# Matmuls of the identity placed ahead of TensorE jobs in the planned idle time of two attention stages

### What does this kernel compute?

```python
x = x + attn_latent(layernorm(x), ...)     # x: (2, 2048, 256) f32
x = x + ffn(layernorm(x), w_gate, w_up, w_down)
x = x + attn_rotary(layernorm(x), ...)
x = x + ffn(layernorm(x), w_gate, w_up, w_down)

def ffn(x, ...):
    h = silu(fp4_linear(x, w_gate)) * fp4_linear(x, w_up)   # both sides rounded to fp4 in blocks of 16
    return fp4_linear(h, w_down)

def attention(q, k, v):                    # both attentions, causal
    scores = where(causal, q @ k.T * scale, -inf)
    return softmax(scores) @ v
```

### What does the change do?

After the plan has run, a new step walks TensorE's jobs in planned order. Before a job that takes a bank, where the plan has TensorE idle for over 300 ns and busy for under 0.62 of the 3.4 us ahead of it, it books a number of filler matmuls: 0.85 of the planned time between the bank's release and the job's start, at 230 ns each, at least 1 and at most 44. On the chip a filler multiplies the 128x128 identity (bf16) with itself, repeated to 512 columns, into the very bank that the job then overwrites. It is issued after the wait for the bank and ahead of the waits for the job's data, so in every job the wait for the bank now comes first. Three planned durations of the start change too.

```diff
+WARM = 0.62
 ...
             if holds:
-                self.slot[key], self.prior[key] = where, self.filled[where]
+                prior = self.filled[where]
+                self.open_at[key] = self.done[self.freed_by[prior]] + 230 if prior else 0.0
+                self.slot[key], self.prior[key] = where, prior
 ...
+    def keep_warm(self, share, start=0.0, window=3400, column=230):
+        busy, free = [], start
+        for key in self.order:
+            if self.jobs[key][0] != "PE":
+                continue
+            begins, ends = self.starts[key], self.starts[key] + self.jobs[key][1]
+            if key in self.open_at:
+                at = max(free, self.open_at[key])
+                used = sum(max(0.0, min(e, begins) - max(b, begins - window)) for b, e in busy[-60:])
+                count = int(0.85 * (begins - at - 100) / column)
+                if used < share * window and begins - free > 300:
+                    count = min(max(count, 1), int(window * 3 / column))
+                    self.warm[key] = count
+                    busy.append((begins - count * column, begins))
+            busy.append((begins, ends))
+            free = ends
 ...
-    for name, ns in (("x0", 9500), ("wq", 4000), ...
+    for name, ns in (("x0", 5500), ("wq", 5000), ...
-        p.job(f"project{c}_PE", "PE", ("absorb", n), 1000, ...
+        p.job(f"project{c}_PE", "PE", ("absorb", n), (3400, 1000)[n], ...
 ...
+    for n, bank in enumerate(banks):
+        p.open_at[("scores", *bank)] = p.done[("exp", *banks[n - SCORE_BANKS])] + 230 if n >= SCORE_BANKS else 0.0
+    p.keep_warm(WARM, 2600.0)      # latent stage; the rotary stage: p.keep_warm(WARM)
 ...
                 def free_slot(op):
                     if schedule.prior[op] is not None:
                         wait_freed(pe, schedule.prior[op])
+                    keep_warm(op, slot(op))
                     return slot(op)
+
+                def keep_warm(op, out):
+                    for _ in range(schedule.warm.get(op, 0)):
+                        nc.tensor.matmul(out[:].rearrange("p (h n) -> p h n", h=GH), kept["ident16"][:],
+                                         kept["ident16"][:].unsqueeze(1).to_broadcast([P, GH, P]), start=True, stop=True)
 ...
                 def turn_x(op):
                     _, c, k = op
+                    out = free_slot(op)
                     pe.wait_ge(have_xn, c + 1)
-                    out = free_slot(op)
 ...
                 def scores(op):
+                    out = ps_s[number % SCORE_BANKS]
+                    wait(pe, probs_ready, number - SCORE_BANKS + 1)
+                    keep_warm(op, out)
                     if n < 2 and bank == 0:
                         pe.wait_ge(max_loaded[u % 2], 32 * (u // 2 + 1))
 ...
-                    wait(pe, probs_ready, number - SCORE_BANKS + 1)
-                    out = ps_s[number % SCORE_BANKS]
```

More of the change, by code:

```diff
@@ L137, in __init__ @@
         self.table, self.lands = {}, {}
+        self.open_at, self.warm = {}, {}
     def job(self, stream, engine, key, ns, follows=(), holds=False, frees=None, port=False, lands=0):
@@ L245, in earlier @@
         return [(kind, n, *more)] if n >= 0 else []
-    for name, ns in (("x0", 9500), ("wq", 4000), ("kv", 500), ("x1", 2000), ("masks", 1500), ("wo", 4500), ("x2", 2000), ("x3", 2000)):
+    for name, ns in (("x0", 5500), ("wq", 5000), ("kv", 500), ("x1", 2000), ("masks", 1500), ("wo", 4500), ("x2", 2000), ("x3", 2000)):
         p.job("in", "IN", ("in", name), ns)
@@ L279, in absorb @@
         c = 0
-        p.job(f"project{c}_PE", "PE", ("absorb", n), 1000, [("in", ("wq", "wo")[n])], holds=True)
+        p.job(f"project{c}_PE", "PE", ("absorb", n), (3400, 1000)[n], [("in", ("wq", "wo")[n])], holds=True)
         p.job(f"project{c}_ACT", "ACT", ("from", "absorb", n), 600, [("absorb", n)], frees=("absorb", n))
@@ L491, in plan_own @@
     p.finish = p.run(urgency, ("values",))
+    for n, bank in enumerate(banks):
+        p.open_at[("scores", *bank)] = p.done[("exp", *banks[n - SCORE_BANKS])] + 230 if n >= SCORE_BANKS else 0.0
+    p.keep_warm(WARM)
     return p
@@ L948, in piece @@
                         pe.wait_ge(keys_stacked[k], 16 * n_key_stacks)
-                    nc.tensor.matmul(free_slot(op)[:, 0:w], stacks.q[0:MROW, u % att.ring, row * P:(row + 1) * P],
+                    nc.tensor.matmul(out[:, 0:w], stacks.q[0:MROW, u % att.ring, row * P:(row + 1) * P],
                                      stacks.k[0:MROW, g % att.kv_groups, c * CH:c * CH + w], start=True, stop=True).then_inc(slot_filled, 1)
@@ L954, in turn @@
                     u = op[1]
+                    out = free_slot(op)
                     pe.wait_ge(row_max_ready, u + 1)
-                    nc.tensor.matmul(free_slot(op)[0:rows, 0:P], row_max[u % 2][:], ident[:], start=True, stop=True).then_inc(slot_filled, 1)
+                    nc.tensor.matmul(out[0:rows, 0:P], row_max[u % 2][:], ident[:], start=True, stop=True).then_inc(slot_filled, 1)
                 def turn_gu(op):
                     c, first = divmod(op[1], -(-GU_TILES // GH))
+                    out = free_slot(op)
                     pe.wait_ge(rounded, GU_PARTS)
-                    out = free_slot(op)
                     for i, t in enumerate(range(first * GH, min(GU_TILES, (first + 1) * GH))):
@@ L1512, in free_slot, with keep_warm @@
                         wait_freed(pe, schedule.prior[op])
+                    keep_warm(op, slot(op))
                     return slot(op)
+                def keep_warm(op, out):
+                    for _ in range(schedule.warm.get(op, 0)):
+                        nc.tensor.matmul(out[:].rearrange("p (h n) -> p h n", h=GH), ident16[:],
+                                         ident16[:].unsqueeze(1).to_broadcast([P, GH, P]), start=True, stop=True)
                 def turn_tables(op):
@@ L1605, in scores @@
                     scored[0] += 1
+                    wait(pe, probs_ready, number - SCORE_BANKS + 1)
+                    keep_warm(op, ps_s[number % SCORE_BANKS])
                     if n < 2 and bank == 0:
                         pe.wait_ge(max_loaded[u % 2], 32 * (u // 2 + 1))
-                    wait(pe, probs_ready, number - SCORE_BANKS + 1)
                     out = att.heads_of(ps_s[number % SCORE_BANKS][:])
```

### What did one profiled run look like?

How to read it: one execution, slowest core, us unless ns; L and a number is a source line. 1 busy time by engine, 2 the same in 40 slices (tenths; PEclk the granted TensorE clock), 3 DMA queues, 4 the chain that set the end, 5 groups by cost and what they waited for, 6 DMA issues and landing times.

```text
span 813.2 us, 12917 instructions; the slowest of 8 cores (805.9 to 813.2 us)
## 1 busy us (share of the span) xinstructions
PE 726.0 (89%) x3938; PEld 415.7 (51%) x3938; DVE 567.2 (70%) x1416; ACT 367.1 (45%) x763; POOL 280.4 (34%) x307
## 2 busy tenths in 40 slices
PE   4998987998999999999888898999788999999864
PEld 4445544554545445443666677777442233344543
DVE  2327577889899999600599999997639999824523
ACT  2432405541555556675133444454432057687611
POOL 4221005661676886767422334233310000002010
PEclk9996877995899999999999999999758599999966
DMA  8440071012000000000120000000100000000000
GB/s 233 101 113 21 7 178 31 2 38 69 1 2 2 15 2 16 2 15 1 43 35 1 1 2 1 0 1 2 26 1 15 0 1 2 9 9 21 14 14 6
DMA packets 22300, 21.47 MB, mean 26 GB/s; under 512 B 8634, under 2 KB 16828, under 8 KB 22204
## 3 DMA queue, kind: packets, MB, share of 16 engines
q1 hardware_dynamic: 21468, 19.07, 9.3%
q0 software_dynamic: 768, 1.57, 0.8%
HBM read 11.29 MB, written 0.62 MB: 15 GB/s over the span
## 4 chain that ended last, share of the span: by engine, by line
PE 25%; DVE 12%; issue 8%; ACT 4%; POOL 2%; DMA 0%; POOLq 0%; SPq 0%; ACTq 0%; DVEq 0%
PE rotary_ps_slot L1589 5%; PE rotary_ps_slot L1668 4%; PE rotary_ps_out L1629 4%; PE rotary_ps_slot L1685 3%; PE rotary_ps_scores L1611 3%; ACT rotary_probs L1719 3%; DVE rotary_h_work L2029 2%; DVE rotary_piece_max L1952 1%; DVE rotary_h_source L2050 1%; PE rotary_ps_slot L1555 1%; PE rotary_ps_slot L1543 1%; PE rotary_ps_slot L1648 1%; PE rotary_ps_slot L1644 1%; DVE rotary_tile_shift L2005 1%; PE rotary_ps_slot L1677 1%
## 5 line engine op out<-in xcount | busy, mean ns | idle before, releaser
L1131 ACT ACTIVATE latent_probs<-latent_ps_scores 128x512 f32<-128x512 f32 (+1 forms) x320 | 148.8, 547 | 156.7 <-PE latent_ps_scores L991 95.3
L1203 POOL TENSOR_TENSOR latent_both<-latent_probs 128x512 f32<-128x512 f32 (+2 forms) x144 | 156.9, 1113 | 84.3 <-ACT latent_probs L1131 83.6
L949 PE MATMUL latent_ps_slot<-latent_k_stack,latent_q_stack 96*128 96x512 f32 (+3 forms) x320 | 130.7, 462 | 11.4 <-DVE latent_piece_max L1267 7.8
L1263 DVE TENSOR_REDUCE latent_piece_max<-latent_ps_slot 128x1 f32<-128x512 f32 x192 | 119.1, 680 | 11.2 <-PE latent_ps_slot L949 10.7
L991 PE MATMUL latent_ps_scores<-latent_q_stack,latent_k_stack 98*128 98x512 f32 (+1 forms) x320 | 118.5, 417 | 2.2 <-ACT latent_probs L1131 2.0
L1719 ACT ACTIVATE rotary_probs<-rotary_ps_scores 128x512 f32<-128x512 f32 (+3 forms) x160 | 72.4, 553 | 68.5 <-PE rotary_ps_scores L1611 53.2
L949 PEld LDWEIGHTS latent_ps_slot<-latent_k_stack,latent_q_stack 96*128 96x128 f32 x320 | 65.1, 214 | 64.7 <-issue 58.5
L991 PEld LDWEIGHTS latent_ps_scores<-latent_q_stack,latent_k_stack 98*128 98x128 f32 x320 | 64.3, 203 | 25.3 <-ACT latent_probs L1131 12.0
L1589 PE MATMUL rotary_ps_slot<-rotary_k_stack,rotary_q_stack 96*128 96x512 bf16 x160 | 66.7, 462 | 6.4 <-DVE rotary_piece_max L1952 3.2
L1267 DVE CUSTOM_DVE_ANT_0 latent_ps_slot<-latent_ps_slot,future_q 128x128 f32<-128x128 f32 (+3 forms) x128 | 60.3, 511 | 15.1 <-PE latent_ps_slot L949 14.3
L1015 PE MATMUL latent_ps_out<-latent_probs,latent_v_tiles 128*32 128x512 f32 (+3 forms) x640 | 69.4, 552 | 0.4 <-ACT latent_probs L1131 0.4
(11 more groups left out here) (190 smaller groups left out, 1136.4 us busy)
## 6 DMA issues: line engine op xcount, KB each, us to landing
latent_q_stack<-w_gate_up_T_high SPq DMA_DIRECT2D x32, 128.0 KB, 2.5
x_tok<-in_x SPq DMA_DIRECT2D x4, 512.0 KB, 9.4
latent_q_stack<-w_gate_up_T_low SPq DMA_DIRECT2D x16, 128.0 KB, 2.6
latent_inverse_all<-latent_inverse SPq DMA_DIRECT2D x28, 64.0 KB, 1.9
latent_k_stack<-latent_k_part POOLq DMA_DIRECT2D x24, 64.0 KB, 2.4
raw_gu<-in_w_gu SPq DMA_DIRECT2D x1, 1408.0 KB, 10.3
latent_probs<-in_wqT_a SPq DMA_DIRECT2D x1, 1024.0 KB, 8.9
latent_probs<-in_wo_a SPq DMA_DIRECT2D x1, 1024.0 KB, 9.3
```

The source lines that it names most:

```text
L949: nc.tensor.matmul(free_slot(op)[:, 0:w], stacks.q[0:MROW, u % att.ring, row * P:(row + 1) * P], stacks.k[0:MROW, g % att.kv_groups, c * C ...
L1131: nc.scalar.activation(probs[:, s % att.probs_slots, bank, off:], ps_s[number % SCORE_BANKS][:, off:], ACT.Exp, scale=att.scale).then_inc( ...
L1203: nc.gpsimd.tensor_tensor(both[:, a % SUM_BUFFERS, bank, off:], probs[:, 2 * pair % att.probs_slots, bank, off:], probs[:, (2 * pair + 1) ...
L1263: nc.vector.reduce_max(piece_max[:, u, row, c:c + 1], scored, AX_X).then_inc(slot_read, 1)
```

### What were the times without the change?

| | |
|---|---|
| time, median of 3 runs | 814.09 us (812.97 to 815.25) |
| time of the profiled execution | 814.98 us |
| its span, slowest core (core 1) | 813.2 us (all cores 805.9 to 813.2) |
| mean granted TensorE clock | 0.893 on core 1 (0.893 to 0.900) |
| busy: TensorE / VectorE / ScalarE / GpSimd | 726.0 / 567.2 / 367.1 / 280.4 us |

### What did the forecast say?

The change pays only where TensorE runs at low clock and the end waits for it: 6, 3, 4 and 5 us make 18 us at best, less 5 us for fillers leaves 13 us, so 801 us, between 787 and 819 us.

### Faster or slower?

Faster: a run takes 1.6% less time than it did.

The kernel with the change takes 800.91 us (median; 800.22 to 802.81) against 814.13 us before, a ratio of 0.9841 with a 95% interval of 0.982 to 0.9863: 13.2 us less. The profiled execution took 800.22 us; its span is 798.4 us on the slowest core, now core 7, and the mean granted clock rose from 0.893 to 0.900 over the cores to 0.970 to 0.976. TensorE is busy for 733.3 us on that core, 7.3 more than before, although the 249 fillers of the plain banks alone hold 77.0 us (106 of 415 ns and 143 of 388 ns): the records of all other matmuls together became about 70 us shorter.

The account below looks back on a forecast made before the run.

Parts of the forecast that it names:

- VectorE paces the middle of the rotary attention, so the half clock is free there: Middle of 560 to 660 us: VectorE reads a piece in 679 ns, TensorE makes one in 507 ns; most half-clock time is free.
- The chain on either side of that middle gains 6 and 3 us, the tail 4 us: TensorE on the chain at half clock: 6 us recoverable at 585 to 612 us, 3 at 645 to 660, 4 in the tail.
- The latent stage gives 5 us, because VectorE is busy for 143 of 180 us: Latent stage, 60 to 240 us, clock at 0.68 to 0.87: 5 us counted, with VectorE busy 143 of 180 us.
- What stands against it are fillers that hold up ready work, 5 us: Fillers planned at full clock take about half a microsecond each in the slow stretch and delay ready work: 5 us taken off.

### Why was the prediction right in its total and wrong in its latent stage?

The main cause of the 13.2 us is that matmuls of the rotary stage that the end waits for run at full clock where they ran at half: the median over the cores fell from 102.6 to 96.8 us from the first rotary scores to the last piece, and from 50.1 to 44.5 us in the tail. With the fillers of the rotary stage alone the kernel took 804.7 us, a ratio of 0.9795 to runs of the kernel before beside it, with every latent stretch unchanged; without any filler, the rest of the change kept, it took 825.0 us, ratio 1.0095. The latent stage gave nothing net: what the clock gained there a re-planned start took back.

- *VectorE paces the middle of the rotary attention, so the half clock is free there.* Right. With the 44 fillers ahead of pieces left out the clock fell to 0.50 there, VectorE stayed busy for 24.0 of 24 us, and the stretch from the first scores to the last piece became only 1.4 us longer on three of the four cores read (3.7 us on the other), where all rotary fillers together had made it 5.3 us shorter. The Trainium skill, page "TensorE: Matmul & The Clock Gate", section "HAM oscillation — how this bites in real kernels", tells of waits for DMA that send TensorE back to half rate; the trace agrees that waits come before the half rate, but in that run they were short and for VectorE: 0.21 us before each of five pieces, ahead of the fall from a granted 1.00 to 0.50.
- *The chain on either side of that middle gains 6 and 3 us, the tail 4 us.* Right in kind, and in part by luck: medians over the cores give 4.5 us up to the first scores (18.6 to 14.1), 5.8 us from there to the last piece (102.6 to 96.8) and 5.6 us in the tail (50.1 to 44.5), 15.9 us against 13. Without any filler the last two took 100.8 and 50.0 us, so some 4 us and all of the tail's are the fillers' own. Of the first 4.5 us this is not shown: without any filler that stretch took 15.2 us (12.9 to 17.7 over the cores), and with the same fillers in it, in kernels whose latent stage was planned as before, it took 12 to 13 us on eight cores and 19.4 to 19.5 us on the other eight. In the one trace of the change all eight cores ran its projections at full clock.
- *The latent stage gives 5 us, because VectorE is busy for 143 of 180 us.* This is the step that failed. VectorE's 79% left room: the higher clock is worth about 16 us there. From the first scores to the last piece it is 10.7 us (260.6 to 249.9; 260.7 without any filler). Before the first scores it is 5 to 6 us (73.3 to 68.2 in the old order, 88.0 to 82.2 in the new one), more than half of it before 20 us, where the prediction, which looked at 60 to 240 us, counted nothing. With the three planned durations put back, so that the latent stage kept its old order under the fillers, the kernel took 786.3 us, ratio 0.959, and the latent stage ended 14.6 us earlier than before.
- *What stands against it are fillers that hold up ready work, 5 us.* The cost was another one, and three times as large. The change also edits three planned durations, which the prediction left out of its sum; with them the plan hoists a chunk's transposes ahead of the projections whose end they must await, two of three banks stand blocked, and projections wait 1.4 us each for the third. Without fillers the first latent scores started at 88.0 us in place of 73.3 us. Fillers that hold up ready work were seen, but not in the change: with rotary fillers alone, on three cores where they ran at half clock, the transpose of the row maxima came 16.1 us after the last transposes of x, and 14.2 us after them at the same clock without fillers. With the change it came 8.9 to 9.4 us after them, and no such cost shows.

(The medians of the stretches don't add up exactly to the 13.2 us: the median core starts its last matmul 14.7 us earlier, and the metric is the slowest core.) So two terms were each off by about 10 us, and cancelled: a latent gain of 16 us in place of 5, and a cost of 14 to 15 us in place of 5. That the forecast of 801 us met the measured 800.9 us was luck: the 5 us counted for the latent stage and the 5 us taken off came to nothing, as the latent stage with its new plan did, though neither term was right; and of the rotary stage's 15.9 us, forecast as 13, the fillers are not shown to have made the 4.5 us up to the first scores.

### What carries over to other kernels?

Read the granted clock beside the busy share: a stretch at 97% busy and half clock, as the 24 us above, is slow work with short waits in it, and fillers there pay as far as TensorE, and not the engine that it feeds, is on the chain. When a change edits a plan's durations together with what it is named for, diff the planned order of each engine first; here the edit of the order alone cost nearly as much as one of the two stages gained. A busy share of 79% on the other engine was no bound on the gain: from the first latent scores to the last piece core 1 became 11.6 us faster while VectorE's work stayed at 222.08 and 219.02 us. Fillers whose number is planned at full clock cost time where they run at half, 1.9 us in one place here. And before a change is credited with a stretch, read that stretch on every core, and in a kernel that has the rest of the change without its main part.

### What did the runs show of the hardware that was not expected?

The same instructions take up to twice as long on one core as on another, by the clock that a core happens to have. In the run with fillers in the rotary stage alone the stretch from the last transposes to the first rotary scores took 19.4 us on three cores and 12.0 to 12.1 us on five. The 16 matmuls of the last query projection, first on core 0 and then on core 5 of that run (start, duration, line, tile, count), behind the same three fillers and pieces and the same idle time of 2.55 us ahead of these; the granted clock is 0.50 and 1.00 there:

```profile
592.01 3.64 PE L1590 MATMUL rotary_ps_slot<-rotary_wq,rotary_xn_T 128*32 128x512 f32 x16
```

```profile
584.75 1.92 PE L1590 MATMUL rotary_ps_slot<-rotary_wq,rotary_xn_T 128*32 128x512 f32 x16
```

Fillers don't settle it: without any filler this stretch took 12.9 to 13.1 us on two cores, 15.0 to 15.3 us on three and 17.6 to 17.7 us on three. Since the metric is the slowest of eight cores, one core at the longer time can cost all of the 7 us. The tail has another. In the kernel with the change it takes 44.5 or 44.6 us on seven cores and 42.8 us on core 5, where, behind the same 30 fillers and 1.47 us of idle time (1.48 us on core 7), the last 12 matmuls take 2.83 us in place of the 4.51 us of core 7:

```profile
790.75 0.88 PE L1727 MATMUL rotary_ps_slot<-ident,rotary_quantized 128*128 128x128 f32 x6 [1.47 <-POOL rotary_quantized L1942]
792.47 2.83 PE L1735 MATMUL rotary_ps_slot<-w_down_T,rotary_hidden_T 128*128 128x256 f32 x12 [0.83 <-ACT rotary_hidden_T L1806]
```
